# A decoder's first stage with the state matmuls two slots behind, a third feature buffer and the mask columns written in two parts

## The chip, the core and the metric

The kernel runs on one core of one Trainium2 chip. Its engines are TensorE (PE, with its weight loads shown apart as PEld), VectorE (DVE), ScalarE (ACT), GpSimd (POOL) and SyncE (SP), which issues most DMAs. Each runs its own instructions in their written order and waits for the others by semaphores. The metric is the device time of one execution in microseconds; the time given is a median over runs.

## What is computed

The reference is a decoder of two layers on x, 16 batch entries of 56 tokens and 256 channels, with a context of 16 entries of 1500 tokens. The part that matters here is the first two sublayers: a gated long convolution over the tokens (the code has x as (l, b, d), so it runs along the 16 entries), and a linear attention on the context:

```python
q_prime = relu(einsum('bhnd,fd->bhnf', q, Wqf))
k_prime = relu(einsum('bhnd,fd->bhnf', k, Wkf)) * attention_mask[:, None, :, None]
kv = einsum('bhnf,bhne->bhfe', k_prime, v)
k_sum = sum(k_prime, axis=2)
out = einsum('bhmf,bhfe->bhme', q_prime, kv) / (einsum('bhmf,bhf->bhm', q_prime, k_sum)[..., None] + 1e-08)
```

Each sublayer is followed by a residual and a layer norm. Expert layers, a causal attention and a softmax cross attention follow; they are not touched.

## The kernel before

decoder_kernel runs three stages one after the other: linear_layers (line 207), middle_stages and top6_experts_stage. The change lies in the first. It computes both the convolution and the linear attention in one merged program, in which each engine has a block of its own with one loop over SLOTS = B * NTT = 192 slots.

A slot s stands for one tile of 125 context tokens: i = s // 12 is the batch entry and t = s % 12 the tile in it. Float32 values are split into a high and a low bf16 part, ch and cl for the context, kh and kl for keys, fh and fl for features, and the two halves of vb for values, so one product takes three matmuls or, in the state, two.

In each slot PE issues values(i, t), 6 matmuls (line 487); features(i, t, 0) and features(i, t, 1), 4 matmuls each (line 497); in odd slots keys for a group of four tiles further on, 6 wide matmuls (line 474); its share of the convolution, conv(s), and of the queries, query(s); and last state(s - 1), 16 small matmuls (line 510). The state adds k_prime^T v of one tile into two PSUM banks (KV_BANK) over the 12 tiles of an entry. Its right operand is vb[:, t, p, 0:66]: 32 high values, a column with the high part of the mask, 32 low values, a column with the low part of the mask. The mask columns give k_sum. A state matmul of f reads the feature tile fh or fl, which has two buffers, t % 2.

ACT copies what PE leaves in PSUM: values into vb (line 672), features through Relu into fh (line 668, one instruction for each of the two groups), keys into kh (line 656). After the third slot of each four it also makes the high part of the next context group (line 664). In slot t = 1 weights_of_tokens(i) writes the mask columns of all 12 tiles of entry i into vb (line 680, two instructions), once the last state of the entry before is done (kv_ps).

DVE makes the low parts: values (line 777), features (line 784), keys (line 772); then comes its own conv(s): statistics, the short convolution (lines 822 to 826), products (line 847), the filter's taps in slots 37 to 98 (lines 853 and 859), and its share of the queries. At the head of slot t = 1 it reads the finished state of entry i - 1 out of PSUM, state(i - 1): a copy and four adds (lines 791 and 796), which end in kv_ready. POOL makes the low part of the context; SP and POOL issue the DMAs that lay the keys out for the feature matmuls.

What orders the work is this hand-written sequence and its semaphores. Before PE starts features(i, t, c) it waits until DVE has subtracted the same group c of the slot before (f_ready), since both are in the same PSUM bank. The first state of an entry (t == 0) waits for m_ready (the mask columns) and for kv_ready (the old sum has been read):

```python
            def state(i, t):
                pe.wait_ge(v_ready, i * NTT + t + 3)
                pe.wait_ge(f_ready, (i * NTT + t) * 2 + 2 + 2)
                if t == 0:
                    pe.wait_ge(m_ready, i + 1)
                    pe.wait_ge(kv_ready, i + 1)
```

Of the kernel before, what the change touches and what calls it, by code (L numbers as in the profile page):

```python
# [60 lines left out]
class Env:  # L61
# [19 lines left out]
    def sb(self, ctx, name, shape, dt):  # L81
        return ctx.enter_context(self.nc.sbuf_tensor(name, shape, dt))

    def sem(self, name):
        self.stage_sems.append(self.nc.alloc_semaphore(name))
        return self.stage_sems[-1]
# [17 lines left out]
def bcast(ap, dim, n):  # L104

    ap = ap.unsqueeze(dim)
    shape = list(ap.shape)
    shape[dim] = n
    return ap.broadcast_to(shape)
# [97 lines left out]
def linear_layers(env):  # L207
# [7 lines left out]
    TAPS = 2 * B  # L215
    HALF = TOK // 2
    HB = B // 2
    SLOTS = B * NTT
    T_BANK, F_BANK, KV_BANK = 5, 3, 6
    V_BANK, K_BANK = (2, 0, 2, 1), (1, 0)  # L220
# [8 lines left out]
    with ExitStack() as ctx:  # L229
# [13 lines left out]
        kh = sb("kh", [P, NG, 2, GN], BF16)  # L243
        kl = sb("kl", [P, NG, 2, GN], BF16)
        vb = sb("vb", [TT, NTT, NPAIR, 66], BF16)
        fh = sb("fh", [TT, 2, 2, 512], BF16)
        fl = sb("fl", [TT, 2, 2, 512], BF16)
        tick = sb("tick", [P, 1], F32)
        kv1 = sb("kv1", [P, 2, 4, 33], F32)
        kvbd = sb("kvbd", [P, B, NPAIR, KVW], F32)  # L250
# [32 lines left out]
        wf_hi, wf_ready = sem("wf_hi"), sem("wf_ready")  # L283
        f_ps, f_hi, f_ready = sem("f_ps"), sem("f_hi"), sem("f_ready")
        m_ready = sem("m_ready")
        kv_ps, kv_own, kv_ready, bd_zero = sem("kv_ps"), sem("kv_own"), sem("kv_ready"), sem("bd_zero")

        zeroed, x_loaded, small_loaded = sem("zeroed"), sem("x_loaded"), sem("small_loaded")
        conv_loaded, query_loaded = sem("conv_loaded"), sem("query_loaded")
# [177 lines left out]
        def _(pe):  # L467
# [10 lines left out]
            def values(i, t):  # L478
                q, last = t // GT, i == B - 1
                pe.wait_ge(v_ready, i * NTT + t + 1)  # L480
                if t % GT == 1 and not (last and q == 2):
                    pe.wait_ge(kt_ready, (i * NG + q + 2) * 2 + 2)
                if t % GT == 3 and not (last and q >= 1):
                    pe.wait_ge(kt_ready, (i * NG + q + 2) * 2 + 3)
                rows = slice(t * TT, (t + 1) * TT)
                for n, (k, (a, b)) in enumerate((k, ab) for k in range(KD) for ab in THREE):
                    m = pe.matmul(ps[0:TT, bank(t), 0:D], cs[a][:, k, rows], wv(b, k), start=(n == 0), stop=(n == 5))
                m.then_inc(v_ps, 1)

            def features(i, t, c):  # L490
                g, j = t // GT, t % GT
                if j == 0 and c == 0:
                    pe.wait_ge(kk_ready[g], 16 * 8 * (i + 1))
                    pe.wait_ge(kl_ready[g], 16 * 4 * (i + 1))
                pe.wait_ge(f_ready, (i * NTT + t) * 2 + c + 1)
                for pair in range(4):
                    m = pe.matmul(ps[0:TT, F_BANK + c, pair * HPF:(pair + 1) * HPF],  # L497
                                  kk[:, g, pair, c, j * TT:(j + 1) * TT], wf[:, :], start=True, stop=True)
                m.then_inc(f_ps, 1)

            def state(i, t):
                pe.wait_ge(v_ready, i * NTT + t + 3)
                pe.wait_ge(f_ready, (i * NTT + t) * 2 + 2 + 2)
                if t == 0:
                    pe.wait_ge(m_ready, i + 1)
                    pe.wait_ge(kv_ready, i + 1)
                for p in range(NPAIR):
                    c, o, a = p // 4, (p % 4) * 66, (p % 4) * HPF
                    for f, w in ((fh, 66), (fl, 33)):
                        m = pe.matmul(ps[:, KV_BANK + c, o:o + w], f[:, t % 2, c, a:a + HPF], vb[:, t, p, 0:w],  # L510
                                      start=(t == 0 and p % 4 == 0 and w == 66), stop=(t == NTT - 1),
                                      skip_group_check=True)
                if t == NTT - 1:
                    m.then_inc(kv_ps, 1)

            def turn(src, into):
                for k in range(KD):
# [117 lines left out]
            for s in range(SLOTS):  # L635
                i, t = divmod(s, NTT)
                values(i, t)
                features(i, t, 0)
                features(i, t, 1)
                if made(i, t):  # L640
                    keys(*made(i, t))
                conv(s)
                query(s)
                if s:
                    state(*divmod(s - 1, NTT))
            state(B - 1, NTT - 1)
            attend(NT - 1)
            attended(NT - 1)
# [4 lines left out]
        def _(act):  # L653
# [11 lines left out]

            def features(i, t, c):
                act.wait_ge(f_ps, (i * NTT + t) * 2 + c + 1)
                act.activation(fh[:, t % 2, c, :], ps[0:TT, F_BANK + c, :], ACT.Relu).then_inc(f_hi, 1)  # L668

            def values(i, t):  # L670
                act.wait_ge(v_ps, i * NTT + t + 1 + NTT)
                act.activation(vb[:, t, :, 0:32], ps[0:TT, bank(t), 0:D].rearrange("p (a e) -> p a e", a=NPAIR),
                               ACT.Copy, scale=mask[:, i, t:t + 1]).then_inc(v_hi, 1)

            def weights_of_tokens(i):

                if i:
                    act.wait_ge(kv_ps, i)
                for lo, m in ((32, mh), (65, ml)):
                    n = act.activation(vb[:, :, :, lo], bcast(m[:, i, :], 2, NPAIR), ACT.Copy)  # L680
                n.then_inc(m_ready, 1)

            def conv(s):
# [66 lines left out]
            for s in range(SLOTS):  # L750
                i, t = divmod(s, NTT)
                values(i, t)
                features(i, t, 0)
                features(i, t, 1)
                if made(i, t):
                    keys(*made(i, t))
                if t == 1:
                    weights_of_tokens(i)
                if t % GT == GT - 1 and i + 1 < B:
                    context(i + 1, t // GT)  # L760
                conv(s)
                query(s)
# [4 lines left out]
        def _(v):  # L767
# [13 lines left out]

            def features(i, t, c):
                v.wait_ge(f_hi, (i * NTT + t) * 2 + c + 1)
                v.scalar_tensor_tensor(fl[:, t % 2, c, :], ps[0:TT, F_BANK + c, :], 0.0, fh[:, t % 2, c, :],  # L784
                                       ALU.max, ALU.subtract).then_inc(f_ready, 1)

            def state(i):

                v.wait_ge(kv_ps, i + 1)
                acc = ps[:, KV_BANK:KV_BANK + 2, 0:4 * 66].rearrange("p c (a w) -> p c a w", w=66)  # L790
                v.tensor_copy(kv1[:, :, :, :], acc[:, :, :, 0:33]).then_inc(kv_own, 1)
                v.wait_ge(kv_own, i + 1)
                for h in range(2):
                    rows = slice(h * 64, h * 64 + 64)
                    for dst, a, w in ((16 * h, 16 * h, 16), (32 + h, 32, 1)):
                        m = v.tensor_tensor(kvbd[rows, i, :, dst:dst + w].rearrange("p (c a) w -> p c a w", c=2),
                                            acc[rows, :, :, 33 + a:33 + a + w], kv1[rows, :, :, a:a + w], ALU.add)
                m.then_inc(kv_ready, 1)
# [121 lines left out]
                    keys(0, g, c)  # L920
            for s in range(SLOTS):
                i, t = divmod(s, NTT)
                if t == 1 and i:
                    state(i - 1)
                values(i, t)
                features(i, t, 0)
                features(i, t, 1)
                if made(i, t):
                    keys(*made(i, t))
                conv(s)  # L930
                query(s)
# [1651 lines left out]
```

## Time and profile before

| | |
|---|---|
| median of 3 runs | 2319.52 us (2318.73 to 2321.76) |
| profiled execution | 2319.6 us |
| its span, first to last instruction | 2317.8 us |
| PE busy | 2111.6 us, 91% |
| DVE busy | 1572.7 us, 68% |
| ACT busy | 1184.7 us, 51% |
| POOL busy | 1562.6 us, 67% |
| granted TensorE clock, mean | 0.962 of 2.4 GHz |

Busy shares over the whole span mix three stages with different limits. The stage of the change ends at about 642 us. A timeline row gives when an instruction began, how long it took, and in brackets how long its engine was idle before it and who ended that. PE's matmuls overlap, so the distance from one start to the next tells more than the length of one.

### The profile page before, as it was taken

How to read it: one execution, taken by the hardware profiler on the slowest of the kernel's cores; microseconds unless marked ns; L12 is line 12 of the kernel's file. 1: busy time of each engine (PE TensorE's matmuls, PEld its weight loads, DVE VectorE, ACT ScalarE, POOL GpSimd, SP SyncE). 2: the span in 40 equal slices, each digit the busy share in tenths (PEclk: the TensorE clock that was granted, in tenths of full speed). 3: DMA queues.
4: the chain of work that ended last, by engine and by line, in shares of the span. 5: the costliest groups of instructions: out<-in, count | busy, mean ns of one | idle time of the engine just before them, and what ended most of it. 6: DMA issues, size and time to landing. Idle time of an engine off the chain costs nothing. (4 is left out here: it accounts for less than half of the span.)

```text
span 2317.8 us, 58001 instructions
## 1 busy us (share of the span) xinstructions
PE 2111.6 (91%) x24253; PEld 1662.6 (72%) x24318; DVE 1572.7 (68%) x3093; ACT 1184.7 (51%) x2119; POOL 1562.6 (67%) x1366
## 2 busy tenths in 40 slices
PE   5888888999869668899999999999999999987997
PEld 3666667777745356688888888888888888854454
DVE  4799988777745695566666666667666676654334
ACT  4767776767611326555555555555555555521111
POOL 5334334332226346799999999999999999972664
PEclk9999999999979688899999999999999999998999
DMA  6454554545332100000000000000000000001531
GB/s 176 123 165 121 169 169 123 156 126 144 98 119 76 55 1 28 34 29 29 28 2 28 28 29 28 28 24 6 29 29 28 28 28 2 29 10 61 152 117 37
DMA packets 91466, 156.15 MB, mean 67 GB/s; under 512 B 14673, under 2 KB 70702, under 8 KB 91206
## 3 DMA queue, kind: packets, MB, share of 16 engines
q1 hardware_dynamic: 85062, 140.14, 19.7%
q0 software_dynamic: 6144, 12.30, 2.1%
q8 instruction: 193, 3.16, 0.6%
q14 instruction: 67, 0.55, 0.1%
HBM read 89.94 MB, written 25.58 MB: 50 GB/s over the span
## 5 line engine op out<-in xcount | busy, mean ns | idle before, releaser
L2295 DVE SCALAR_TENSOR_TENSOR gc_s<-ps,gc_rk,gc_mask 128x224 f32<-128x224 f32 x768 | 304.8, 446 | 227.7 <-PE ps L2117 224.0
L412 POOL TENSOR_TENSOR ll_cl<-ll_c,ll_ch 128x1000 bf16<-128x1000 f32 x48 | 107.8, 2247 | 351.8 <-ACT ll_ch L664 351.8
L2038 POOL TENSOR_TENSOR gc_pl<-gc_s 128x896 bf16<-128x896 f32 x192 | 321.8, 1690 | 7.6 <-ACT gc_s L2241 7.5
L2230 ACT ACTIVATE x_chan<-ps,cols 128x512 f32<-128x512 f32 (+1 forms) x192 | 130.0, 677 | 346.1 <-PE ps L2083 345.8
L2134 PE MATMUL ps<-gc_vf,gc_s 128*112 128x129 bf16 x1536 | 285.2, 224 | 0.5 <-POOL gc_pl L2038 0.5
L2095 PE MATMUL ps<-shared_w,shared_raw 128*128 128x128 bf16 x4608 | 283.5, 218 | 0.0
L2134 PE MATMUL ps<-gc_vf,gc_pl 128*112 128x129 bf16 x1536 | 282.8, 221 | 0.0
L2134 PE MATMUL ps<-gc_vl,gc_s 128*112 128x128 bf16 x1536 | 282.3, 219 | 0.0
L2095 PEld LDWEIGHTS ps<-shared_w,shared_raw 128*128 128x128 bf16 x4608 | 270.6, 96 | 13.4 <-ACT gc_kf L2231 0.4
L2083 PE MATMUL ps<-shared_raw,shared_w 128*128 128x512 bf16 (+1 forms) x1088 | 262.6, 377 | 8.8 <-POOL gc_vf L2022 5.5
L2241 ACT ACTIVATE gc_s<-gc_s 128x896 f32<-128x896 f32 x192 | 182.9, 953 | 146.2 <-DVE gc_s L2329 143.2
L784 DVE SCALAR_TENSOR_TENSOR ll_fl<-ps,ll_fh 125x512 bf16<-125x512 f32 x384 | 246.5, 683 | 4.3 <-ACT ll_fh L668 3.9
L2027 POOL TENSOR_TENSOR gc_sql<-x_chan 128x512 bf16<-128x512 f32 (+1 forms) x192 | 195.9, 1020 | 69.3 <-ACT x_chan L2230 69.3
L2117 PE MATMUL ps<-qbuf,gc_kf 128*128 128x224 bf16 x1536 | 242.0, 259 | 0.4 <-DVE gc_s L2295 0.4
L668 ACT ACTIVATE ll_fh<-ps 125x512 bf16<-125x512 f32 x384 | 214.1, 597 | 34.3 <-PE ps L497 31.1
L2329 DVE TENSOR_TENSOR gc_s<-gc_s,ps 128x896 f32<-128x896 f32 x192 | 201.5, 1079 | 27.1 <-PE ps L2151 27.1
L2310 DVE TENSOR_TENSOR ps<-gc_s,ps 128x448 f32<-128x448 f32 x320 | 199.4, 623 | 9.2 <-DVE ps L2310 0.5
L2134 PEld LDWEIGHTS ps<-gc_vl,gc_s 128*112 128x112 bf16 x1536 | 201.6, 131 | 0.0
L2134 PEld LDWEIGHTS ps<-gc_vf,gc_s 128*112 128x112 bf16 x1536 | 200.1, 130 | 0.9 <-POOL gc_pl L2038 0.8
L2049 POOL TENSOR_TENSOR gc_vl<-gc_vf 128x512 bf16<-128x512 f32 x192 | 199.7, 1040 | 0.0
L2117 PE MATMUL ps<-qbuf,gc_kl 128*128 128x224 bf16 x768 | 198.7, 259 | 0.0
L2134 PEld LDWEIGHTS ps<-gc_vf,gc_pl 128*112 128x112 bf16 x1536 | 198.5, 129 | 0.0
(271 smaller groups left out, 5487.3 us busy)
## 6 DMA issues: line engine op xcount, KB each, us to landing
ll_c<-in_ctx_t SPq DMA_DIRECT2D x48, 500.0 KB, 6.3
ll_kk<-ll_kh SPq DMA_DIRECT2D x384, 62.5 KB, 2.3
shared_raw<-ctx_split SPq DMA_DIRECT2D x32, 750.0 KB, 5.2
ll_kk<-ll_kl POOLq DMA_DIRECT2D x192, 62.5 KB, 2.3
ctx_split<-ll_ch SPq DMA_DIRECT2D x48, 250.0 KB, 5.0
ctx_split<-ll_cl SPq DMA_DIRECT2D x48, 250.0 KB, 5.6
e_wtb<-e_rows SPq DMA_DIRECT2D x16, 448.0 KB, 5.4
e_w<-in_w1b SPq DMA_DIRECT2D x8, 736.0 KB, 4.9
```

The costliest lines, as they stand in the source:

```text
L668: act.activation(fh[:, t % 2, c, :], ps[0:TT, F_BANK + c, :], ACT.Relu).then_inc(f_hi, 1)
L784: v.scalar_tensor_tensor(fl[:, t % 2, c, :], ps[0:TT, F_BANK + c, :], 0.0, fh[:, t % 2, c, :], ALU.max, ALU.subtract).then_inc(f_ready, 1)
L2027: pool.tensor_tensor(sql[:, group(g)], sq[:, group(g)], sqh[:, group(g)], ALU.subtract).then_inc(sq_ready, 1)
L2038: pool.tensor_tensor(pl[:, h, lo:hi, :], s[:, h, lo:hi, :], high_of(h, lo, hi, 0, QN), ALU.subtract).then_inc(p_ready, 1)
L2049: pool.tensor_tensor(vl[:, h, at, :], vf[:, h, at, 0:GD], vh[:, h, at, 0:GD], ALU.subtract).then_inc(v_ready, 1)
L2083: m = pe.matmul(ps[:, BANK[g % 2], 0:wide(g)], (wh, wl)[p1][:, 0, c, k * GD:(k + 1) * GD], chl[:, x, p2, c, group(g)], start=(n == 0), sto ...
L2095: m = pe.matmul(ps[:, BANK[(g + 1) % 2], t % GT * GD:(t % GT + 1) * GD], chl[:, x, p1, c, t * P:(t + 1) * P], (wh, wl)[p2][:, 1, c, k * GD ...
L2117: m = pe.matmul(ps[:, SC_BANK[j % 2], o:o + QN], (kh, kl)[p1][:, k % 2, t * P:(t + 1) * P], qbuf[:, b + 1, p2, k * QN:(k + 1) * QN], start ...
L2134: m = pe.matmul(ps[0:HQ, PV_BANK, f * 130:f * 130 + val.shape[-1]], part, val, start=(t == 0 and f == 0 and i == 0), stop=(t == NTT - 1), ...
L2295: m = v.scalar_tensor_tensor(s[:, k % 2, t, :].rearrange("p (a q) -> p a q", q=S), ps[:, SC_BANK[j % 2], o:o + QN].rearrange("p (a q) -> p ...
L2310: v.tensor_tensor(run, pair, run, ALU.max).then_inc(run_own, 1)
L2329: v.tensor_tensor(s[:, unit[1] % 2, at, :], s[:, unit[1] % 2, at, :], bcast(ps[:, MAX_BANK, 0:QN], 1, CT), ALU.subtract).then_inc(d_ready, 1)
```

## The change

It does four things, all in linear_layers.

- PE: state runs two slots behind instead of one, and stands between values and features instead of at the slot's end. What is left of it after the loop is two states.
- fh and fl have three buffers, t % 3.
- The mask columns are written in two parts of six tiles: weights_of_tokens(i, 1) in slot t = 4, weights_of_tokens(i + 1, 0) in slot t = 9 of the entry before; for the first entry the first part in slot 1. Each waits for the states that last read those columns, which now all signal (st_ps in place of kv_ps).
- DVE: the read of the finished sum moves from the head of slot t = 1 to the head of slot t = 2.

```diff
+    HT = NTT // 2
...
-        fh = sb("fh", [TT, 2, 2, 512], BF16)
-        fl = sb("fl", [TT, 2, 2, 512], BF16)
+        fh = sb("fh", [TT, 3, 2, 512], BF16)
+        fl = sb("fl", [TT, 3, 2, 512], BF16)
...
             def state(i, t):
                 pe.wait_ge(v_ready, i * NTT + t + 3)
                 pe.wait_ge(f_ready, (i * NTT + t) * 2 + 2 + 2)
+                if t % HT == 0:
+                    pe.wait_ge(m_ready, 2 * i + t // HT + 1)
                 if t == 0:
-                    pe.wait_ge(m_ready, i + 1)
                     pe.wait_ge(kv_ready, i + 1)
...
-                        m = pe.matmul(ps[:, KV_BANK + c, o:o + w], f[:, t % 2, c, a:a + HPF], vb[:, t, p, 0:w],
+                        m = pe.matmul(ps[:, KV_BANK + c, o:o + w], f[:, t % 3, c, a:a + HPF], vb[:, t, p, 0:w],
...
-                if t == NTT - 1:
-                    m.then_inc(kv_ps, 1)
+                m.then_inc(st_ps, 1)
...
                 values(i, t)
+                if s >= 2:
+                    state(*divmod(s - 2, NTT))
                 features(i, t, 0)
                 features(i, t, 1)
...
-                if s:
-                    state(*divmod(s - 1, NTT))
+            state(B - 1, NTT - 2)
             state(B - 1, NTT - 1)
...
-            def weights_of_tokens(i):
-
+            def weights_of_tokens(i, half):
+
+                at = slice(half * HT, (half + 1) * HT)
                 if i:
-                    act.wait_ge(kv_ps, i)
+                    act.wait_ge(st_ps, (i - 1) * NTT + (half + 1) * HT)
                 for lo, m in ((32, mh), (65, ml)):
-                    n = act.activation(vb[:, :, :, lo], bcast(m[:, i, :], 2, NPAIR), ACT.Copy)
+                    n = act.activation(vb[:, at, :, lo], bcast(m[:, i, at], 2, NPAIR), ACT.Copy)
...
-                if t == 1:
-                    weights_of_tokens(i)
+                if s == 1:
+                    weights_of_tokens(0, 0)
+                if t == 4:
+                    weights_of_tokens(i, 1)
+                if t == 9 and i + 1 < B:
+                    weights_of_tokens(i + 1, 0)
...
-                v.wait_ge(kv_ps, i + 1)
+                v.wait_ge(st_ps, (i + 1) * NTT)
...
-                if t == 1 and i:
+                if t == 2 and i:
                     state(i - 1)
```

How the instructions stand then is shown at two places. First PE in slots 1 and 2 of entry 5 (ll_wh, ll_ch are matmuls of keys where the output is 128x500 and of values where it is 125x256; ll_wf is features, ll_vb is the state). Before:

```order
L474 MATMUL ps<-ll_cl,ll_wh 128x500
L474 MATMUL ps<-ll_ch,ll_wl 128x500
L510 MATMUL ps<-ll_vb,ll_fh 128x66 [waits ll_m_ready,ll_kv_ready,ll_f_ready,ll_v_ready]
L510 MATMUL ps<-ll_vb,ll_fl 128x33
...
L510 MATMUL ps<-ll_vb,ll_fl 128x33
L487 MATMUL ps<-ll_wh,ll_ch 125x256 [waits ll_v_ready]
L487 MATMUL ps<-ll_wl,ll_ch 125x256
...
L487 MATMUL ps<-ll_wh,ll_cl 125x256
L497 MATMUL ps<-ll_wf,ll_kk 125x128 [waits ll_f_ready]
L497 MATMUL ps<-ll_wf,ll_kk 125x128 x3
```

After, with line numbers shifted by one or two:

```order
L475 MATMUL ps<-ll_cl,ll_wh 128x500
L475 MATMUL ps<-ll_ch,ll_wl 128x500
L488 MATMUL ps<-ll_wh,ll_ch 125x256 [waits ll_v_ready]
L488 MATMUL ps<-ll_wl,ll_ch 125x256
...
L488 MATMUL ps<-ll_wh,ll_cl 125x256
L512 MATMUL ps<-ll_vb,ll_fh 128x66 [waits ll_m_ready,ll_kv_ready,ll_f_ready,ll_v_ready]
L512 MATMUL ps<-ll_vb,ll_fl 128x33
...
L512 MATMUL ps<-ll_vb,ll_fl 128x33
L498 MATMUL ps<-ll_wf,ll_kk 125x128 [waits ll_f_ready]
L498 MATMUL ps<-ll_wf,ll_kk 125x128 x3
```

The six values matmuls moved ahead of the sixteen of the state, which keep the waits for m_ready and kv_ready; features follow the state.

Second DVE in slots 0 to 2 of entry 2, where ll_kv and ll_kvbd are the read of the finished sum. Before, from the end of slot 0:

```order
L826 SCALAR_TENSOR_TENSOR ll_uc<-ll_up,cols,ll_uc 128x1024 [waits ll_v_own]
L791 COPY ll_kv<-ps 128x264 [waits ll_kv_ps]
L796 TENSOR_TENSOR ll_kvbd<-ps,ll_kv 64x8x16 [waits ll_kv_own]
L796 TENSOR_TENSOR ll_kvbd<-ps,ll_kv 64x8
L796 TENSOR_TENSOR ll_kvbd<-ps,ll_kv 64x8x16
L796 TENSOR_TENSOR ll_kvbd<-ps,ll_kv 64x8
L777 SCALAR_TENSOR_TENSOR ll_vb<-ps,ll_mask,ll_vb 125x8x32 [waits ll_v_hi]
L784 SCALAR_TENSOR_TENSOR ll_fl<-ps,ll_fh 125x512 [waits ll_f_hi] x2
L772 SCALAR_TENSOR_TENSOR ll_kl<-ps,cols,ll_kh 128x500 [waits ll_kt_hi]
L847 TENSOR_TENSOR ll_uc<-ll_uc 128x1024 [waits ll_short_done]
```

After, from slot 1 on:

```order
L784 SCALAR_TENSOR_TENSOR ll_vb<-ps,ll_mask,ll_vb 125x8x32 [waits ll_v_hi]
L791 SCALAR_TENSOR_TENSOR ll_fl<-ps,ll_fh 125x512 [waits ll_f_hi] x2
L779 SCALAR_TENSOR_TENSOR ll_kl<-ps,cols,ll_kh 128x500 [waits ll_kt_hi]
L854 TENSOR_TENSOR ll_uc<-ll_uc 128x1024 [waits ll_short_done]
L829 TENSOR_SCALAR ll_uc<-ll_up,cols 128x1024 [waits ll_v_own,ll_up_ready]
L798 COPY ll_kv<-ps 128x264 [waits ll_st_ps]
L803 TENSOR_TENSOR ll_kvbd<-ps,ll_kv 64x8x16 [waits ll_kv_own]
L803 TENSOR_TENSOR ll_kvbd<-ps,ll_kv 64x8
L803 TENSOR_TENSOR ll_kvbd<-ps,ll_kv 64x8x16
L803 TENSOR_TENSOR ll_kvbd<-ps,ll_kv 64x8
L784 SCALAR_TENSOR_TENSOR ll_vb<-ps,ll_mask,ll_vb 125x8x32 [waits ll_v_hi]
L791 SCALAR_TENSOR_TENSOR ll_fl<-ps,ll_fh 125x512 [waits ll_f_hi] x2
```

The copy and the four adds moved from ahead of slot 1's values to ahead of slot 2's, behind the low keys and the convolution's two instructions of slot 1.

## Rows read from the trace of the kernel before

**Rows 1.** Stretches (start:end, length, busy us (count) per engine, granted clock, DMA share, GB/s).
```profile
28.00:155.00 127.00, 112.55 (x1260) 82.54 (x1258) 104.51 (x179) 88.83 (x170) 39.81 (x50) 0.95 0.46 135
155.00:340.00 185.00, 151.89 (x2022) 116.90 (x2021) 172.93 (x312) 133.31 (x243) 77.25 (x96) 1.00 0.54 152
340.00:642.00 302.00, 274.29 (x3611) 229.94 (x3609) 235.10 (x461) 212.57 (x414) 101.24 (x141) 0.98 0.47 133
```

**Rows 2.** Waits, 28 to 642 us (who <- whom: us in total, times, longest).
```profile
ACT ll_vb L672 <- PE ps L487: 76.2, 95, 2.0
...
PE ps L510 <- ACT ll_vb L680: 18.4, 11, 1.9
```

**Rows 3.** Timeline, PE, 229.2:237 (start, us, engine, line, operation, [idle before <- releaser]).
```profile
229.31 0.44 PE L497 MATMUL ps<-ll_wf,ll_kk 96*125 96x128 bf16 x4 [0.16 <-DVE ll_fl L784]
...
232.92 0.19 PE L510 MATMUL ps<-ll_vb,ll_fh 125*128 125x66 bf16 x1 [1.91 <-ACT ll_vb L680]
...
233.37 0.30 PE L487 MATMUL ps<-ll_wh,ll_ch 128*125 128x256 bf16 x1
...
234.05 0.63 PE L497 MATMUL ps<-ll_wf,ll_kk 96*125 96x128 bf16 x8
...
235.99 0.44 PE L497 MATMUL ps<-ll_wf,ll_kk 96*125 96x128 bf16 x4 [0.18 <-DVE ll_fl L784]
```

**Rows 4.** Timeline, ACT, the same stretch.
```profile
231.05 0.68 ACT L656 ACTIVATE ll_kh<-ps,cols 128x500 bf16<-128x500 f32 x1 [0.67 <-PE ps L474]
231.63 0.62 ACT L680 ACTIVATE ll_vb<-ll_mh 125x96 bf16<-125x96 bf16 x1
231.80 0.87 ACT L680 ACTIVATE ll_vb<-ll_ml 125x96 bf16<-125x96 bf16 x1
234.25 0.47 ACT L672 ACTIVATE ll_vb<-ps,ll_mask 125x256 bf16<-125x256 f32 x1 [1.58 <-PE ps L487]
234.62 1.07 ACT L668 ACTIVATE ll_fh<-ps 125x512 bf16<-125x512 f32 x2
...
236.47 0.60 ACT L668 ACTIVATE ll_fh<-ps 125x512 bf16<-125x512 f32 x1
```

**Rows 5.** Timeline, DVE, the same stretch.
```profile
229.53 0.43 DVE L791 COPY ll_kv<-ps 128x264 f32<-128x264 f32 x1
229.99 0.76 DVE L796 TENSOR_TENSOR ll_kvbd<-ps,ll_kv 64x128 f32<-64x128 f32 x4
...
232.37 0.73 DVE L772 SCALAR_TENSOR_TENSOR ll_kl<-ps,cols,ll_kh 128x500 bf16<-128x500 f32 x1
233.02 0.44 DVE L859 SCALAR_TENSOR_TENSOR ll_y<-ll_uc,cols,ll_y 128x224 f32<-128x224 f32 x1
...
235.25 1.29 DVE L784 SCALAR_TENSOR_TENSOR ll_fl<-ps,ll_fh 125x512 bf16<-125x512 f32 x2
```

**Rows 6.** Stretches of DVE's convolution work in t = 1 slots (first, second, sum of eight).
```profile
115.98:118.03 2.05, 2.05 (x32) 1.86 (x30) 1.94 (x3) 0.85 (x3) 0.00 (x0) 1.00 1.07 356
162.00:163.85 1.85, 1.80 (x32) 1.56 (x30) 1.81 (x4) 1.46 (x4) 0.00 (x0) 1.00 1.05 372
...
sum 7.42, PE 7.37 PEld 6.94 DVE 7.24 ACT 2.71 POOL 0.00; mean PE 0.92 PEld 0.87 DVE 0.91 ACT 0.34 POOL 0.00
```

**Rows 7.** Timeline, DVE, 157:166 (slots 37 and 38).
```profile
161.35 0.73 DVE L772 SCALAR_TENSOR_TENSOR ll_kl<-ps,cols,ll_kh 128x500 bf16<-128x500 f32 x1
...
164.24 1.28 DVE L784 SCALAR_TENSOR_TENSOR ll_fl<-ps,ll_fh 125x512 bf16<-125x512 f32 x2
```

**Rows 8.** Timeline, ACT, 30:37 (slots 1 and 2).
```profile
33.30 0.68 ACT L656 ACTIVATE ll_kh<-ps,cols 128x500 bf16<-128x500 f32 x1 [1.90 <-PE ps L474]
```

**Rows 9.** Timeline, PE, the same stretch.
```profile
36.30 0.64 PE L497 MATMUL ps<-ll_wf,ll_kk 96*125 96x128 bf16 x8
```

**Rows 10.** Timeline, DVE, the same stretch.
```profile
34.01 0.74 DVE L772 SCALAR_TENSOR_TENSOR ll_kl<-ps,cols,ll_kh 128x500 bf16<-128x500 f32 x1 [1.75 <-ACT ll_kh L656]
```

**Rows 11.** Stretch of slot 1.
```profile
30.00:33.30 3.30, 3.19 (x10) 1.23 (x10) 2.26 (x6) 1.15 (x3) 0.00 (x0) 0.50 0.71 162
```

More of the change, by code:

```diff
@@ L285, in linear_layers @@
         m_ready = sem("m_ready")
-        kv_ps, kv_own, kv_ready, bd_zero = sem("kv_ps"), sem("kv_own"), sem("kv_ready"), sem("bd_zero")
+        st_ps, kv_own, kv_ready, bd_zero = sem("st_ps"), sem("kv_own"), sem("kv_ready"), sem("bd_zero")
         zeroed, x_loaded, small_loaded = sem("zeroed"), sem("x_loaded"), sem("small_loaded")
@@ L667, in features @@
                 act.wait_ge(f_ps, (i * NTT + t) * 2 + c + 1)
-                act.activation(fh[:, t % 2, c, :], ps[0:TT, F_BANK + c, :], ACT.Relu).then_inc(f_hi, 1)
+                act.activation(fh[:, t % 3, c, :], ps[0:TT, F_BANK + c, :], ACT.Relu).then_inc(f_hi, 1)
             def values(i, t):
@@ L783, in features @@
                 v.wait_ge(f_hi, (i * NTT + t) * 2 + c + 1)
-                v.scalar_tensor_tensor(fl[:, t % 2, c, :], ps[0:TT, F_BANK + c, :], 0.0, fh[:, t % 2, c, :],
+                v.scalar_tensor_tensor(fl[:, t % 3, c, :], ps[0:TT, F_BANK + c, :], 0.0, fh[:, t % 3, c, :],
                                        ALU.max, ALU.subtract).then_inc(f_ready, 1)
             def state(i):
-                v.wait_ge(kv_ps, i + 1)
+                v.wait_ge(st_ps, (i + 1) * NTT)
                 acc = ps[:, KV_BANK:KV_BANK + 2, 0:4 * 66].rearrange("p c (a w) -> p c a w", w=66)
```

## The prediction

> **What bounds the kernel now.** I read the stretches of the first stage, then its waits, then one crossing from one batch entry to the next on each engine. Only linear_layers is edited, so only the stretch from 28 to 642 us can change by itself; the later stages follow it and move with its end. In that stage no engine is full. DVE works 104.51 us of 127, then 172.93 of 185 (nearly all), then 235.10 of 302; PE 112.55, 151.89 and 274.29 in the same three [rows 1]. Names: slot s is one pass of the main loop, i = s // 12 the batch entry, t = s % 12 the context tile; f0 and f1 are the two feature groups of a slot, and a crossing is the place where t goes from 0 to 2 in a new i. A wait counts only if PE or DVE has nothing else there.
>
> Two waits are what the change aims at. ACT waits 76.2 us for the values matmuls, and PE waits 18.4 us in the state matmuls for the mask columns, up to 1.9 us at once [rows 2]. The second is at the crossings: in slot 61 (i = 5) PE ends its keys matmuls, and the first state matmul starts at 232.92 after 1.91 us idle [rows 3], just after ACT ended the second mask write, 231.80 + 0.87 = 232.67 [rows 4].
>
> **The crossing, before.** ACT turns the keys over at 231.05 (call this moment K), then writes the mask columns, 1.62 us after K the writes are done; 0.25 us later PE starts the state (232.92), takes 0.45 us (to 233.37), then 0.68 us of values, and f0 of slot 62 starts at 234.05, that is K + 3.00 [rows 3, 4]. DVE subtracts those features from 235.25, 1.20 us after f0 [rows 3, 5].
>
> **The crossing, after.** Values now stand ahead of the state, and the mask columns for tiles 0 to 5 are written in slot 9 of the entry before, so both leave this path. But the first state matmul of an entry also waits for kv_ready: DVE must have read the old sum out of PSUM. That read, a copy and four small adds, takes from 229.53 to 229.99 + 0.76 = 230.75, 1.22 us [rows 5]. Before, it stood ahead of slot 1's work on DVE and was long over when PE asked. Now the old sum is complete one slot later, so the read stands ahead of slot 2's work, behind the low part of the keys and behind DVE's convolution work of slot 1. PE arrives with values done and waits for DVE; queued behind that wait on PE are f0, f1 and everything of slot 2, and ACT and DVE then wait for f0. The low part of the keys starts 0.71 us after K where DVE is free (34.01 against 33.30 in slot 1 [rows 8, 10]; the 232.37 of slot 61 is late only by the read that moves away) and holds DVE 0.65 us (232.37 to 233.02) [rows 5]. So, with F for DVE's convolution work of slot 1: the read ends at K + 0.71 + 0.65 + F + 1.22 = K + 2.58 + F. I add 0.06 us for the signal to PE (0.75 us passes from the start of a 0.68 us subtraction to the f0 that it releases) and 0.45 us of state: f0 at K + 3.09 + F. Against K + 3.00 **the crossing gets later by F + 0.09 us, though the 1.91 us wait is gone**; a wait of about the same length for DVE is in its place, less the 0.68 us of values that now run before it.
>
> F is read as the stretch from the end of the keys' work to the next values subtraction, at the crossings that have such work: 2.05 us in slot 25, 1.85 in slot 37, and the eight of them (slots 25, 37, ..., 109) sum to 7.42 us [rows 6]. The filter's rows get narrower with each tap, which is why they differ. The other seven crossings (i = 1 and 10 to 15) have F = 0. Where the slots after a crossing are paced by the subtraction, not by PE, the 0.09 is won back, since f0 to its subtraction shrinks from 1.20 to 1.11 (below). I count 0.09 at six crossings where PE is never idle afterwards: 0.5 us. At slot 37 DVE was late already: without the read its keys' part would start at 161.35 - 1.22 = 160.13, the read would end at 160.13 + 0.65 + 1.85 + 1.22 = 163.85, f0 start 0.51 later, its subtraction 1.11 after that, at 165.47, against 164.24 [rows 7]: 1.23 in place of 1.85. Crossings: 7.42 - 0.62 + 0.5 + 0.1 (slot 73, where DVE is 0.1 late) = **+7.4 us**.
>
> **The first entry** has no old sum to read. Its mask write starts 0.57 us after the keys' copy of ACT at 33.30; f0 of slot 2 started at 36.30 [rows 8, 9]. Now the write is of half the columns. Full ones take 1.05 us for the pair; half ones lie between 0.52 and 1.05, I take 0.65, nearer the lower end since each of the two has 48 elements per partition in place of 96. 33.30 + 0.57 + 0.65 + 0.25 + 0.45 = 35.22: **-1.1 us**.
>
> **Values ahead of the state, everywhere else.** PE's work per slot is the same; values end 0.45 us earlier against f0. What does ACT win? In slot 62 its first feature copy starts at 234.62, 0.57 us after f0 (234.05), since the values copy stands before it; in slot 63 it starts 236.47, 0.48 us after f0 (235.99), bound by the matmuls alone [rows 3, 4]. So a values copy that comes 0.45 us earlier makes the feature copy only 0.09 us earlier: f0 itself has not moved. It counts in the even slots where PE then waits for the subtraction and DVE has room. I find 15 outside the crossings with that 0.57; in five of them the slot before is t = 9 and gets the new mask write. 10 x 0.09 = **-0.9 us**. Slots with t = 4 or 8 are held by ACT's context copy ahead of the values copy, so earlier values win nothing there; in slots where DVE or PE is full, nothing either.
>
> **Mask writes in two parts.** ACT issues 64 such instructions where it had 32. The write at t = 9 stands between the keys' copy and the next values copy. It ends at K + 0.57 + 0.65; that is K + 1.22. The values copy of the next slot starts 0.20 us after f0 (234.25 against 234.05), without a wait of PE at K + 3.00 - 1.91 + 0.20 = K + 1.29, or a little sooner where PE need not start anew [rows 3, 4]. So the write makes it late by 0 to 0.15 us, I take 0.07: 5 x 0.07 = **+0.35 us**. If the half write costs as much as the whole one, 0.4 us more in each of the five, 2 us; below nothing it cannot be, as ACT has more to do there. The write at t = 4 stands ahead of a values copy that has 0.5 us to spare before its features: nothing. No queue of SP or POOL is moved, and no DMA.
>
> **The third feature buffer** frees nothing by itself: the buffer of slot s is read by the state that PE issues before f0 of slot s + 3 in order, and PE is in order. Each state now ends in a signal (176 more). Features and values end in one as well, and the next matmul follows at the same pace (state to values at 233.37, values to f0 at 234.05, with no idle noted) [rows 3]: nothing. The Trainium skill (TensorE: Matmul & The Clock Gate, The cost: per-tile semaphore tail) has increments serialize at about 26 ns each; by that an estimate of 176 x 26 ns = 4.6 us would be added, for a time near 2330. The rows with no idle behind a signalling matmul speak against it.
>
> **Sum.** 7.4 - 1.1 - 0.9 + 0.35 = +5.8 us. The profiled execution took 2319.6 us (span 2317.8); the median of the three runs is 2319.52, so no correction: **2325.4 us**. A change under 0.2% (4.6 us) is about what the measurement cannot tell from none, so this is just beyond it.
>
> **The rivals.**
> 1. *Earlier values come through in full (faster).* The 76.2 us of ACT waits [rows 2] invite this. If f0 were not the limit, each of some 40 even slots with idle PE would win 0.45 us: -18 + 7 = -11, **2309 us**. It decides where the feature copy starts: 0.57 or 0.48 us after f0. The 236.47 row speaks against it, since there the copy waits for features with its values long done. Chance 0.11.
> 2. *The crossings cost nothing (no change).* If the DVE work F that now stands before the read were made up later in the entry, only 0.5 us of 7.4 is left: 2319.6 + 0.5 - 1.1 - 0.9 + 0.35 = **2318.5 us**. For it: between 340 and 642 us DVE works only 235 of 302. Against: six of the eight crossings with F lie in 155 to 342 us, where DVE has 12 us idle in 185 [rows 1] and a hole in it is lost. Chance 0.2.
> 3. *The clock falls more often.* The clock is at 1.2 GHz from 30 to 33.3 us (granted 0.50) and ACT's wait for the keys in that slot is 1.90 us against 0.67 us at 2.4 GHz [rows 4, 8, 11]: about 1.2 us a time. The granted clock of 0.95 over 127 us and of 0.98 over 302 [rows 1] makes 13 and 12 us at the lower level, so there is room for more or fewer. At slots 25 and 37 PE would now stand idle for 1.9 - 0.7 + 2.1 = 3.3 us in a row, longer than any crossing before. Two to five more falls: **2328 to 2331 us**. The Trainium skill (TensorE: Matmul & The Clock Gate, A second HAM failure mode: psum-queue depth-cycling) says that short idle times between groups of matmuls make the clock go to and fro; here 1.9 us waits at slots 49, 61, 73 and 85 cost no fall (granted 1.00 from 155 to 340 [rows 1]). Chance 0.09.
> 4. *The signals cost time.* Rows are rounded to 0.01 us, so up to 0.02 us behind each signalling state can hide in them: 176 x 0.02 = 3.5 us where PE sets the pace, **2329 us**. Against: no row of values or features has any idle behind such a matmul [rows 3]. Chance 0.03.
>
> **How the numbers follow.** The forecast with its own range (2322 to 2329) has 0.57. Range for 8 in 10: from the case of no cost, 2317.5, to that of two more falls, 2330.5. Slower by over 0.2%: most of the forecast (0.41) and rivals 3 and 4 (0.12), 0.53. Within: the rest of the forecast (0.16) and rival 2 (0.18), 0.34. Faster: rival 1 and a little of rival 2, 0.13.
>
> **What would show it.** The waits of the state line: no longer on the mask write but on DVE's read (kv_ready), 14 or 15 times, 1.2 to 3.4 us each. f0 of slot 2 starts K + 3.1 + F; largest at slots 26 and 38. The feature copy of ACT starts 0.48 us after f0 in slots like 66. The stage ends near 648 us and all behind it is unchanged in length. It is wrong if the state waits only a few tenths at the crossings, or if even slots away from them get shorter by more than 0.1 us.

## The result and the profile after

| | before | changed |
|---|---|---|
| median of 4 runs | 2319.94 us | 2336.55 us (2332.44 to 2339.13) |
| ratio | | 1.0065, 95% interval 1.0048 to 1.0082 |
| profiled execution, its span | 2319.6 us, 2317.8 us | 2339.1 us, 2337.3 us |
| last state matmul ends | 641.65 us | 657.59 us |

The change makes the kernel slower by 16.6 us; 5.8 were forecast, and the time lies outside the range. The sign and the place are as forecast, the size is not. The profiled execution was the slowest of the four; the mean granted clock of all four is 0.955 to 0.957, against 0.958 to 0.964 in the runs of the kernel before. Of its 19.5 us, 15.9 are in the first stage, and 3.6 in the stages behind it, which were not touched.

The stretches of the changed kernel follow. They are the same three parts of the stage as in [rows 1], moved with the work:

```profile
28.00:158.00 130.00, 113.88 (x1246) 85.02 (x1247) 104.31 (x179) 90.11 (x177) 41.13 (x53) 0.93 0.46 133
158.00:352.00 194.00, 160.90 (x2026) 128.13 (x2025) 173.59 (x313) 132.13 (x253) 77.57 (x96) 0.96 0.51 145
352.00:658.00 306.00, 279.26 (x3624) 235.71 (x3622) 234.20 (x461) 215.68 (x429) 101.11 (x141) 0.97 0.46 132
```

DVE is busy as long as before (173.59 against 172.93 us in the middle part), in 9 us more. What fell is the granted clock: 0.93, 0.96 and 0.97 against 0.95, 1.00 and 0.98. In the middle part it had not fallen once.

Its waits in the stage, against [rows 2]:

```profile
PE ps L512 <- DVE ll_kvbd L803: 31.8, 15, 4.3
ACT ll_vb L674 <- PE ps L488: 24.3, 32, 1.9
...
PE ps L512 <- ACT ll_vb L683: 0.2, 1, 0.2
```

PE's wait in the state (line 512 now) for the mask columns is gone but for 0.2 us, and 31.8 us of waits for DVE's read (ll_kvbd) are in its place, 15 times, up to 4.3 us. ACT's wait for values fell from 76.2 to 24.3 us, and next to no time came of it.

The crossing at slots 61 and 62, as in [rows 3 to 5], on PE, ACT and DVE in turn:

```profile
242.55 0.19 PE L512 MATMUL ps<-ll_vb,ll_fh 125*128 125x66 bf16 x1 [2.47 <-DVE ll_kvbd L803]
...
243.00 0.66 PE L498 MATMUL ps<-ll_wf,ll_kk 96*125 96x128 bf16 x8
...
244.83 0.44 PE L498 MATMUL ps<-ll_wf,ll_kk 96*125 96x128 bf16 x4
```

```profile
239.46 0.68 ACT L658 ACTIVATE ll_kh<-ps,cols 128x500 bf16<-128x500 f32 x1 [0.67 <-PE ps L475]
240.12 0.47 ACT L674 ACTIVATE ll_vb<-ps,ll_mask 125x256 bf16<-125x256 f32 x1
243.46 1.08 ACT L670 ACTIVATE ll_fh<-ps 125x512 bf16<-125x512 f32 x2 [2.87 <-PE ps L498]
```

```profile
240.17 0.74 DVE L779 SCALAR_TENSOR_TENSOR ll_kl<-ps,cols,ll_kh 128x500 bf16<-128x500 f32 x1 [0.56 <-ACT ll_kh L658]
240.83 0.44 DVE L866 SCALAR_TENSOR_TENSOR ll_y<-ll_uc,cols,ll_y 128x224 f32<-128x224 f32 x1
241.19 0.42 DVE L798 COPY ll_kv<-ps 128x264 f32<-128x264 f32 x1
241.65 0.76 DVE L803 TENSOR_TENSOR ll_kvbd<-ps,ll_kv 64x128 f32<-64x128 f32 x4
...
244.09 1.29 DVE L791 SCALAR_TENSOR_TENSOR ll_fl<-ps,ll_fh 125x512 bf16<-125x512 f32 x2 [1.16 <-ACT ll_fh L670]
```

The keys' copy is at 239.46 (K). DVE takes the keys' low part 0.71 us later, then the filter, and only then the read, which ends at 241.65 + 0.76 = 242.41. The state starts 0.14 us after that, f0 at 243.00 = K + 3.54; the forecast's K + 3.09 + F is K + 3.45. ACT had the values copied at 240.12 and then waited 2.87 us for features.

What the forecast did not have is the clock. Here are the waits at the two crossings with the longest convolution work, and for the first of them the stretch that follows:

```profile
114.07:118.24 4.17, 0.01 (x1) 0.03 (x1) 3.88 (x9) 0.52 (x2) 0.00 (x0) 1.00 1.01 343
118.90:122.30 3.40, 3.40 (x12) 1.86 (x11) 2.44 (x3) 1.08 (x2) 0.00 (x0) 0.50 1.05 350
```

```profile
167.25 0.21 PE L512 MATMUL ps<-ll_vb,ll_fh 125*128 125x66 bf16 x1 [4.30 <-DVE ll_kvbd L803]
...
167.91 1.09 PE L498 MATMUL ps<-ll_wf,ll_kk 96*125 96x128 bf16 x8
```

PE does nothing for 4.17 us, and then runs a stretch at 1.2 GHz (granted 0.50). In slot 38 eight feature matmuls take 1.09 us where they took 0.63 in [rows 3]. Stretches of this kind begin within 2 us of the first state matmul in slots 26, 38, 50, 74, 86 and 110, all of which come after a wait of 2.65 us or more. In the stage, from 28 us on, the lower clock holds for 54.6 us in all, against 23.9 before.

### The profile page after: what moved, and what is told of

Its sections match the earlier page's. It is cut to its first block and busy times, and to the rows that moved or that the text cites. A ratio compares the mean times of both kernels' runs of the same rounds, so it can differ in the third digit from the quotient of the medians.

```text
span 2337.3 us, 58098 instructions
## 1 busy us (share of the span) xinstructions
PE 2131.9 (91%) x24318; PEld 1681.9 (72%) x24318; DVE 1571.7 (67%) x3093; ACT 1187.5 (51%) x2151; POOL 1562.9 (67%) x1366
## 5 line engine op out<-in xcount | busy, mean ns | idle before, releaser
L2090 PE MATMUL ps<-shared_raw,shared_w 128*128 128x512 bf16 (+1 forms) x1152 | 276.4, 377 | 5.3 <-POOL gc_vf L2029 5.3
```

The lines of the kernel that those rows point to most:

```text
L2090: m = pe.matmul(ps[:, BANK[g % 2], 0:wide(g)], (wh, wl)[p1][:, 0, c, k * GD:(k + 1) * GD], chl[:, x, p2, c, group(g)], start=(n == 0), sto ...
```

## The experiments

Each is a change to the changed kernel unless it says otherwise. A shift below is the start of the features' low part on DVE in a slot, less the same of the profile before.

**1. The read earlier.** In slot t = 1 behind the features:

```diff
-                if t == 2 and i:
-                    state(i - 1)
                 values(i, t)
                 features(i, t, 0)
                 features(i, t, 1)
+                if t == 1 and i:
+                    state(i - 1)
```

> The changed kernel with one thing moved: DVE reads the finished sum in slot t = 1 behind the features' low parts, ahead of the keys' low part, in place of at the head of slot t = 2. Theory A (the loss is PE's wait for this read at the 15 crossings, and what the clock does after it): the state's wait on the read goes (31.8 us in the changed kernel to under 3), f0 of slot 2 comes at about K + 1.0, and where DVE is not full 1.0 to 1.7 us is won against the kernel before; in all about 2303 us, between 2298 and 2308. Theory B (the later state or the third buffer themselves cost time): still above 2325 us.

Measured 2303.6 us, ratio 0.9922 (0.9902 to 0.9941). The forecast of theory A holds in time, but not in the wait, which was to be under 3 us:

```profile
PE ps L512 <- DVE ll_kvbd L803: 11.1, 12, 1.8
```

PE arrives ahead of DVE still, by 0.2 to 1.8 us. One call moved on DVE turns 16.6 us lost into some 17 won, so neither the later state nor the third buffer is what makes the change slow.

**2. The state at the slot's end**, two slots behind as in the change:

```diff
-                if s >= 2:
-                    state(*divmod(s - 2, NTT))
                 features(i, t, 0)
...
                 query(s)
+                if s >= 2:
+                    state(*divmod(s - 2, NTT))
```

> The changed kernel with the state, still two slots behind, put back to the slot's end, behind keys, convolution and queries. DVE's read is over by then, so theory A expects no wait of the state for it, but the read still stands ahead of slot 2's work on DVE: about 2308 us, between 2302 and 2313. If the order of values and state in all slots is worth 0.45 us each (rival 1 of the prediction) it would lose that here and be near 2320.

Measured 2314.2 us, ratio 0.9969 (0.9957 to 0.9981): a miss by 1 us beyond the range. The read was not over by then:

```profile
PE ps L512 <- DVE ll_kvbd L803: 16.7, 11, 3.3
```

PE comes to the end of slot 2 before DVE has begun slot 2, so it waits in 11 crossings, now with features already issued. With slot 2's features issued ahead of the wait, the read behind slot 1's convolution work on DVE costs far less than it does in the change (2314.2 against 2336.6 us), but still some.

**3. PE kept busy in the wait.** Thirty matmuls in entries 2 to 9 that write a bank in which nobody reads then:

```diff
                 values(i, t)
+                if t == 2 and 2 <= i < 10:
+                    pe.wait_ge(v_ready, i * NTT + 4)
+                    for n in range(30):
+                        pe.matmul(ps[:, 0, 0:P], wh[:, 0:P], wh[:, 0:P], start=True, stop=True)
```

> The changed kernel with 30 matmuls of 128 columns (results unused) between values and state in slot t = 2 of entries 2 to 9, about 1.7 us of PE work inside a wait of 2.3 us or more. If the part of the loss that the forecast missed (some 10 us) is the clock falling after these waits, the falls at slots 26, 38, 50, 74, 86 and 110 go and the time is about 2327 us, the forecast's own sum. If the forecast missed it elsewhere, the time stays at 2334 to 2339.

Measured 2325.3 us, ratio 1.0017 (1.0004 to 1.0029). More work on PE makes the kernel 11 us faster. The lower clock right after the waits of slots 50, 74, 86 and 110 is gone (37.5 us of it in the stage, from 54.6). After slots 26 and 38, where 2.49 and 2.63 us of idle time remained, it is not.

**4. The mask parts alone**, on the kernel before: weights_of_tokens, its calls and its waits as in the change, m_ready awaited in halves. With them come the signals of all states (st_ps), on which the waits rest; nothing else of the change is in it.

```diff
-                if t == 1:
-                    weights_of_tokens(i)
+                if s == 1:
+                    weights_of_tokens(0, 0)
+                if t == 4:
+                    weights_of_tokens(i, 1)
+                if t == 9 and i + 1 < B:
+                    weights_of_tokens(i + 1, 0)
```

> The kernel before with the mask columns written in two parts and nothing else of the change (state one slot behind at the slot's end, two feature buffers, read at the head of t = 1). The waits for the mask columns (25 us of them) go and no other takes their place, since the read is long over: crossings 1.0 to 1.9 us earlier where DVE is not full, 13 us in all: about 2306 us, between 2299 and 2310. If mask writes in two parts cost as much as they free, 2320.

Measured 2305.3 us, ratio 0.9929 (0.9908 to 0.9950). This one part holds nearly all that the change had to give. The lower clock in the stage fell as well, from 23.9 to 12.7 us, which was not in the expectation.

**5. The read where it was before**, at the head of slot t = 1, with all the rest of the change:

```diff
-                if t == 2 and i:
+                if t == 1 and i:
                     state(i - 1)
```

> The changed kernel with DVE's read of the finished sum back at the head of slot t = 1, where it stood before. All the rest of the change stays: state two slots behind, values ahead of it, three feature buffers, mask columns in two parts. Theory A (only the read's place behind the convolution work makes the change slow): 2303 us, between 2300 and 2306, and no wait of the state for the read over 1 us. Against the run with the mask parts alone (2305.3 us) it shows what two slots behind and values first are worth: by the prediction's 0.09 us in 10 to 20 slots about 1 us; by its rival 1 it would be some 15 us.

Measured 2300.4 us, ratio 0.9923 (0.9905 to 0.9942), the fastest kernel here; once more, beside experiment 9:

> The same kernel as the run with the read at the head of t = 1, once more beside the one above, for its time on the same chip: 2300 us, between 2298 and 2303.

Measured 2302.0 us, ratio 0.9928 (0.9910 to 0.9946). The state's wait for the read:

```profile
PE ps L512 <- DVE ll_kvbd L803: 0.2, 1, 0.2
```

Against the mask parts alone that is some 4 us less, where the expectation had 1, and the ratios to the kernel before cannot tell the two apart. Rival 1's 15 us are not there.

**6. All waits filled**, the kernel of experiment 3 with a count for each entry:

```diff
-                if t == 2 and 2 <= i < 10:
+                if t == 2 and FILL.get(i):
...
-                    for n in range(30):
+                    for n in range(FILL[i]):
```

with FILL = {1: 26, 2: 66, 3: 66, 4: 40, 5: 36, 6: 44, 7: 38, 8: 34, 9: 42, 10: 14, 12: 18, 13: 14, 15: 10}.

> The changed kernel with matmuls of unused results between values and state in slot t = 2 of all entries but 0, 11 and 14, so many that they fill the wait but for some 0.4 us (66 in entries 2 and 3, 10 to 44 elsewhere). In the run with 30 of them in entries 2 to 9 the clock still fell at the two longest waits (slots 26 and 38). If it falls because PE is idle there, these two falls go as well and 2 to 5 us are won against that run's 2325.3: 2320 to 2323.5. If filling has done what it can, 2325 or more.

Measured 2319.7 us, ratio 0.9996 (0.9985 to 1.0007), 0.3 us under the range: as fast as the kernel before, 17 us under the changed one, by up to 66 useless matmuls a crossing. PE and clock around slots 26 and 38:

```profile
161.98 0.19 PE L513 MATMUL ps<-ll_vb,ll_fh 125*128 125x66 bf16 x1 [0.62 <-DVE ll_kvbd L808]
...
162.42 0.66 PE L499 MATMUL ps<-ll_wf,ll_kk 96*125 96x128 bf16 x8
```

```profile
110.00:125.00 15.00, 14.52 (x182) 11.51 (x181) 12.46 (x21) 8.41 (x15) 2.15 (x3) 1.00 0.96 303
160.00:178.00 18.00, 15.47 (x217) 12.40 (x215) 16.76 (x30) 11.39 (x22) 5.53 (x6) 1.00 0.65 205
```

The clock is at 2.4 GHz throughout these two stretches. From 28 us to the stage's end 10.1 us are not, and 6.7 of them lie before 34.7 us, ahead of the first state. The state still starts only when the read is done (0.62 us of idle time left), so this kernel shows each crossing's delay without the clock. Its time as a whole is another matter: the lower clock that the kernel before has near 57, 143 and 388 us, away from these waits, is gone in this profile too.

**7. The wait of the kernel before filled**, 26 matmuls ahead of the state in slot t = 1 of entries 1 to 9:

```diff
+                if t == 1 and 1 <= i < 10:
+                    for n in range(26):
+                        pe.matmul(ps[:, 2, 0:P], wh[:, 0:P], wh[:, 0:P], start=True, stop=True)
                 if s:
                     state(*divmod(s - 1, NTT))
```

> The kernel before with 26 matmuls of unused results (1.45 us) ahead of the state in slot t = 1 of entries 1 to 9, inside its wait of 1.9 us for the mask columns. If waits of 1.9 us already make the clock fall now and then (slots 98 and 111 in the profile), the time goes to 2316 to 2318.5; if only waits over 2.5 us do, it stays at 2320.

Measured 2318.7 us, ratio 0.9995 (0.9983 to 1.0007): not told apart from no change. In its profile, of the slowest of its ten runs (2327.8 us), the lower clock after slot 98 is gone, the one near slot 111 is not, and a new one has come at 607.8 us (below). Whether waits of 1.9 us cost the kernel before anything stays open.

**8. The read ahead of the convolution work** of slot t = 1, behind the keys' low part:

```diff
-                if t == 2 and i:
-                    state(i - 1)
...
                 if made(i, t):
                     keys(*made(i, t))
+                if t == 1 and i:
+                    state(i - 1)
                 conv(s)
```

> The changed kernel with the read in slot t = 1 behind the keys' low part, but ahead of DVE's convolution work. It takes the F of the prediction (7.4 us over eight crossings) off PE's wait: every crossing then waits to K + 2.58 and f0 starts at K + 3.09. The waits become about 2.1 us each in place of 2.3 to 4.3, and the clock should fall less often. Forecast by the prediction's terms: 1.3 for the 0.09s and for the two slots where the work itself is the bound, -1.1, -0.9, +0.35: 2319.6, between 2317 and 2323. If F has no part in it, 2330 or more.

Measured 2323.8 us, ratio 1.0014 (1.0004 to 1.0023), 0.8 us over the range. So F, with what the clock makes of it, is 12.8 of the 16.6 us. The waits that remain:

```profile
PE ps L512 <- DVE ll_kvbd L803: 24.5, 15, 2.4
```

They are 2.11 us at six of the eight crossings that had an F, and 2.45 and 2.20 us at slots 38 and 74. After two of 2.11 us (slots 62 and 86) the clock still fell, and these crossings are 1.09 and 0.97 us late; the crossings of slots 26, 38, 50, 74 and 110 are 0.06 to 0.19 us late, where the prediction had 0.09.

**9. The context copy first.** The kernel of experiment 5, with ACT's copy of the next context group ahead of the keys' copy:

```diff
+                if t % GT == GT - 1 and i + 1 < B:
+                    context(i + 1, t // GT)
                 if made(i, t):
                     keys(*made(i, t))
...
-                if t % GT == GT - 1 and i + 1 < B:
-                    context(i + 1, t // GT)
```

> The kernel with the read at the head of t = 1 (the run before it in this study at 2300.4 us) with one more thing moved: in slots t = 3, 7 and 11 ACT makes the high part of the next context group ahead of the keys' copy, not behind it. The prediction held that earlier values win nothing in the 34 even slots whose values copy waits for this context copy: there the features' copy starts 0.93 us after f0, against 0.48 elsewhere. Moved ahead, the context copy lies in ACT's wait for the keys. If that is what holds these slots, 0.45 us is won in the 17 of them where PE then waits: 2294 us, between 2291 and 2297. If they are held by DVE, no change.

Measured 2333.1 us, ratio 1.0056 (1.0041 to 1.0071): wrong by 39 us, and slower where a gain was forecast. ACT's waits come first, then one place of them, then the same wait in the kernel it was made from (experiment 5, second run):

```profile
ACT ll_ch L666 <- DMA ctx_split<-ll_cl: 18.2, 12, 3.5
```

```profile
247.08 1.04 ACT L666 ACTIVATE ll_ch<-ll_c 128x1000 bf16<-128x1000 f32 x1 [1.46 <-DMA ctx_split<-ll_cl]
248.02 0.66 ACT L658 ACTIVATE ll_kh<-ps,cols 128x500 bf16<-128x500 f32 x1
```

```profile
ACT ll_ch L666 <- DMA ctx_split<-ll_cl: 3.5, 6, 1.0
```

In the code the context copy waits until the old parts of the same group have been written out (kept), and the last to go is the low part. Behind the keys it came late enough (3.5 us of waits); ahead of them it waits 18.2 us, the keys' copy stands behind it, and DVE and PE behind that (PE 20.9 us in the values for the keys' low part). The lower clock comes back with it, 57.8 us in the stage.

## Why the prediction was wrong, and where it was right

**The crossing's terms were right.** Experiment 6 has the delay with no clock in it. The table gives shifts from t = 0 to t = 4 of each entry, in us; "forecast" is F + 0.09 or F, and 1.23 at slot 37, as the prediction has it; for F of the entries not named there the stretch was read in the same way:

| entry (slots) | forecast | clock kept (exp. 6) | changed kernel |
|---|---|---|---|
| 2 (25, 26) | 2.14 | 2.25 | 3.92 |
| 3 (37, 38) | 1.23 | 1.26 | 3.43 |
| 4 (49, 50) | 0.71 | 0.77 | 1.69 |
| 5 (61, 62) | 0.36 | 0.43 | 0.43 |
| 6 (73, 74) | 1.0 | 1.05 | 1.75 |
| 7 (85, 86) | 0.54 | 0.61 | 1.51 |
| 8 (97, 98) | 0.28 | -0.54 | -0.54 |
| 9 (109, 110) | 0.83 | 0.95 | 1.87 |
| 15 (181, 182) | 0.09 | 0.06 | 2.96 |
| 1, 10 to 14 | 0.3 | 0.74 | 0.60 |
| sum | 7.5 | 7.6 | 17.6 |

(At entry 8 the kernel before lost some 0.8 us to the clock in its own run, from 340.6 us on.) So the wait that takes the other's place, its length, F and the 0.09 are as forecast.

**The failed step is the clock's term, which the sum had at zero** and rival 3 at 9 in 100. The last two columns differ by 10 us, in the seven entries in which the clock is at 1.2 GHz in the changed kernel. Six of them (2, 3, 4, 6, 7 and 9) stand behind the long waits of the state and hold 7.3 us: 0.7 to 0.9 us in each of four, 1.7 in entry 2 (why more than in the four is open), and 2.2 in entry 3, where the clock stayed low for longer. Experiments 3 and 6 take such falls away by keeping PE busy and win 11 and 17 us in the medians; a part of the 17 are the falls away from these waits. The seven cost 1.5 us each where rival 3 had two to five at 1.2 us: its price was near, its number and its chance were too low.

**Entry 15 is not shown to be the change's.** Its 2.9 us come from a stretch at the lower clock that begins in another wait, that of PE for the features' low part, which all these kernels have: the kernel before and experiment 6 without a fall, the changed kernel with one, and experiment 7, whose order is that of the kernel before, with one too. The rows are the kernel before, experiment 6, the changed kernel and experiment 7, with its stretch (granted 0.50):

```profile
607.77 0.44 PE L497 MATMUL ps<-ll_wf,ll_kk 96*125 96x128 bf16 x4 [2.40 <-DVE ll_fl L784]
```

```profile
608.97 0.44 PE L499 MATMUL ps<-ll_wf,ll_kk 96*125 96x128 bf16 x4 [2.22 <-DVE ll_fl L796]
```

```profile
621.15 1.28 PE L498 MATMUL ps<-ll_wf,ll_kk 96*125 96x128 bf16 x8 [2.22 <-DVE ll_fl L791]
```

```profile
608.17 1.29 PE L497 MATMUL ps<-ll_wf,ll_kk 96*125 96x128 bf16 x8 [2.40 <-DVE ll_fl L787]
607.80:618.00 10.20, 8.35 (x49) 6.17 (x50) 5.76 (x14) 4.53 (x9) 1.31 (x3) 0.50 0.66 195
```

What makes it fall there in one execution and not in another stays open. Without it the crossings hold 14.7 us, some 7.4 of delay and 7.3 of clock.

**Why the number was missed** is in the prediction itself. It gave the idle time at slots 25 and 37 as 1.9 - 0.7 + 2.1 = 3.3 us, with the shift of f0. But it is the state that waits, and by the prediction's own terms its start moves from K + 1.87 to K + 2.64 + F, by 0.77 + F: 1.9 - 0.7 + 0.8 + 2.1 = 4.1 us at slot 25, where 4.17 was measured. Done for all entries with an F that gives some 2.0 + F, 2.2 us or more in eight of them, in place of "a wait of about the same length". The trace had no wait of the state over 1.92 us, so the argument that 1.9 us had cost no fall at slots 49 to 85 did not reach to these. It also left out slot 97: the stretch that it read ends at 340 us, and the next fall began at 340.6, 1.6 us after a state that had waited 1.91 us. In the changed kernel's profile the falls at a crossing that experiment 6 took away, but that of entry 15, stand behind waits of 2.65 us or more; 2.47 and 2.30 us (slots 62 and 98) had none. That is no boundary, as waits of 2.49 us (experiment 3) and 2.11 us (experiment 8) had one. At the lower clock in the stage, from 28 us on, were 54.6 us in the changed kernel, 37.5 in experiment 3 and 10.1 in experiment 6. The Trainium skill (TensorE: Matmul & The Clock Gate, A second HAM failure mode: psum-queue depth-cycling) says that short idle times between groups of matmuls make the clock go to and fro. The traces agree for the longer waits of the change; for the 1.9 us waits of the kernel before experiment 7 shows no gain.

**The other terms.** First entry: forecast -1.1; f0 of slot 2 came 7.76 us after f0 of slot 0 against 8.66, -0.9. Values first, less the mask writes at t = 9: forecast -0.9 + 0.35; the shifts outside the crossings sum to -1.2 for entries 1 to 15. One part of the stage's 15.9 us is in no term: the features of slot 0 start 1.3 us later than in the profile of the kernel before. They start later, by 0.3 to 1.9 us, in all the other profiles as well, experiment 7's too, so this start is not put down to the change. ACT's feature copy starts 0.46 us after f0 in the changed kernel:

```profile
253.65 0.66 PE L498 MATMUL ps<-ll_wf,ll_kk 96*125 96x128 bf16 x8
```

```profile
254.11 1.08 ACT L670 ACTIVATE ll_fh<-ps 125x512 bf16<-125x512 f32 x2 [0.23 <-PE ps L498]
```

So 52 us less of ACT waiting for values was worth about a microsecond, and rival 1 was rightly put low. Half a mask write takes 0.41 and 0.50 us where the whole took 0.62 and 0.87 ([rows 4]); issued together they hold ACT 0.61 us, where 0.65 was taken. Rival 4, a cost of the signals, shows nowhere. In experiment 4 every state signals and values follow it, as in the kernel before, where only the last of an entry signals. From the state's first matmul to the values it takes 0.44 us:

```profile
226.62 0.19 PE L512 MATMUL ps<-ll_vb,ll_fh 125*128 125x66 bf16 x1
...
227.06 0.30 PE L488 MATMUL ps<-ll_wh,ll_ch 128*125 128x256 bf16 x1
```

In [rows 3] it is 0.45 us (232.92 to 233.37), behind a state that does not signal. Rival 2, that F is made up for later, did not happen: in the changed kernel's profile no entry gives back more than 0.4 us between its t = 4 and the next t = 0.

**That all behind the stage stays equally long** did not hold to the microsecond: it took 1676.2 us before and 1679.8 in the changed kernel's profile, 1673.5 to 1680.6 over all profiles, without a change in the code there.

## What to carry to other kernels

When a change removes a wait of an engine, work out when each of the other semaphores at the same instruction is released, and what work of the releasing engine stands ahead of it in the new order: here the read of an accumulator, moved by one slot, went behind work that nobody on that path needed. Then work out how long TensorE does nothing at a stretch, from the start of the waiting instruction itself, and not only how late the next step is; a longer idle stretch can cost as much again through the clock (here 7.3 us beside 7.4). A transfer hidden behind an instruction is seen only when that instruction moves: look what else it waits for before putting it ahead of others.

## What the hardware did that was not expected

- Useless matmuls in a wait made the kernel faster: 2336.6 us without, 2325.3 with 30 in each of eight waits, 2319.7 with all waits filled.
- Kernels with shorter waits had less of the lower clock in the stage: experiments 4, 5 and 1 had 12.7, 17.1 and 10.9 us, the kernel before 23.9, the changed one 54.6. How much of their gain is the clock's is not shown: one program (experiment 5 and its second run) had 17.1 us in one profile and 10.2 in the other.
- The same program's runs lie further apart than 0.2%: the kernel before ran from 2315.2 to 2324.5 us in 25 runs beside experiments 5 to 8, and from 2317.8 to 2328.6 in 19 beside 1 to 4. Its mean granted clock was 0.958 to 0.964 in all of them. Where the clock falls differs as well: in the two profiles of experiment 5's kernel it falls at 475.4 and 588.0 us in one, and at 237.5 us in the other.
